# Multilayer part of a recommendation tower: layer two with the samples as rows, layer three on VectorE

## The chip, the cores and the metric

The kernel runs on one core of a Trainium2 chip. Its time is the device time of one execution in microseconds; below it, "span" is the time from the first to the last instruction of the profiled execution. TensorE is PE in the profile (its weight loads PEld), VectorE is DVE, ScalarE is ACT, GpSimd is POOL, SyncE is SP; SPq, ACTq are transfers issued by SP and ACT.

## The reference

For 1024 samples, 32 embeddings of 16 dimensions are looked up. Three layers of a cross network follow, whose sums over the 16 dimensions are concatenated with 16 dense features; a multilayer part with 512, 256 and 1 outputs ends the kernel:

```python
for W in (W0, W1, W2):
    xk = relu(einsum('bmd,bhd,mhk->bkd', x0, xk, W))
    outs.append(sum(xk, axis=2))
h = concatenate([z, dense_ctx], axis=1)          # 1024 x 208
h = maximum(h @ W_top1 + b_top1, 0.0)            # 1024 x 512
h = maximum(h @ W_top2 + b_top2, 0.0)            # 1024 x 256
y = h @ W_top3                                   # 1024 x 1
```

## The kernel before

There are 8 tiles of 128 samples, and each is worked in two halves of 8 dimensions (k = 0 and 1), so an operand is 128 x 1024 in float32. Tile 0 is written out, tiles 1 to 5 are a hardware loop on PE, DVE and ACT, tiles 6 and 7 are written out again. SP and POOL are written out throughout.

In each half, a cross layer is a set of elementwise products (DVE, `z_dve`, some on POOL, `z_pool`), each of which PE multiplies with weights into the accumulators `acc` (a *pair*: four matmuls). A DVE product multiplies a PSUM operand `xq` (the layer's input x1 or x2, copied there by ACT in natural order, NAT, and with halves swapped, SWP) with `x0b` from SBUF. Layer 1 (l1) has eight products per half, then come the two layer-0 products of the next half (`x_rot`), then layer 2 (l2) with eight products: three natural ones and four swapped ones on DVE, one on POOL. z_dve has five buffers.

SP's queue decides when operands arrive: the next `x0b` (eight transfers of 512 KB) is issued when the last l2 product of the half is made (`l2_made`, `pool_made`), the layer-0 operands when the last layer-0 product is made. POOL issues the embedding gathers of later tiles, twelve or so behind its l1 products and two behind its l2 product.

The multilayer part of tile t-1 is spread over tile t; its values lie in the PSUM tile `psm`. Half 0: PE sums over the dimensions (L757, L760) and computes layer one (L769), ACT adds bias and relu (L581) to `h1`, laid out with hidden units as rows and samples as columns. Half 1: PE computes layer two (`mlp2`, L777: weights stationary, `h1` moving, 8 matmuls of 128 columns), ACT makes `h2` (`h2_out`, L587: bias and relu) behind its x2 and first x1 copies, and PE computes layer three (`mlp3`, L784: two matmuls with one column of weights) ahead of the last l2 pair. ACT copies the row of 128 results (`y_out`, L595) and writes it out (L597) ahead of its natural copy of x1. Ahead of the transposes of new embeddings in the l2 pairs (L748), PE waits for `h2_relu`, since they overwrite `psm`. For tile 7 the chain runs behind everything else.

At the start, ACT loads `wt2` into a POOL buffer and reorders it into `wt2_s` (L664), behind the like copies of `wt1`; POOL waits for these copies (`mlp_ordered`).

Of the kernel before, what the change touches and what calls it, by code (L numbers as in the profile page):

```python
# [25 lines left out]
def cin_tower(nc, dense_t, ids, tables, w0, w1, w2, wt1, bt1, wt2, bt2, wt3, out):  # L26
# [113 lines left out]
    with ExitStack() as ctx:  # L140
# [36 lines left out]
        wt2_in = z_pool[:, 2, 0, 0:JC1 * F2].rearrange("p (c j) -> p c j", j=F2)  # L177
        wt1_s = [sb(f"wt1_{i}", [wt1_rows[i], JC1, P]) for i in range(2)]
        wt2_s = sb("wt2_s", [P, JC1, JC2, P])
        wt3_s = sb("wt3_s", [P, JC2])  # L180
        bt1_s = sb("bt1_s", [P, JC1])
        bt2_s = sb("bt2_s", [P, JC2])
# [5 lines left out]
        h2 = sb("h2", [P, JC2, P])  # L188
        y_row = sb("y_row", [1, P])
# [48 lines left out]
        h2_relu = sem("h2_relu")  # L238
        y_done = sem("y_done")
        y_copied = sem("y_copied")  # L240
# [101 lines left out]
        def _(pool):  # L342
# [37 lines left out]
            pool.wait_ge(mlp_ordered, 3)  # L380
# [17 lines left out]
        def _(dve):  # L398
# [33 lines left out]

            def body(t):
                first_tile = isinstance(t, int) and t == 0
                for k in range(2):
# [12 lines left out]
                    for i, (v, j) in enumerate(l2_dve(blk(t, k))):  # L448
                        cin_pair(2, t, k, v, j, 3 + v)
                        if k == 1 and i == 4:  # L450
                            add_relu(1, t)
# [25 lines left out]
            add_relu(2, TILES - 1)  # L477

        @block.scalar
        def _(act):  # L480
# [103 lines left out]
            def h2_out(t):  # L584
                act.wait_ge(h2_done, t + 1)
                for jc in range(JC2):
                    ins = nc.scalar.activation(h2[:, jc, :], psm[:, P * jc:P * jc + P], ACT.Relu,  # L587
                                               bias=bt2_s[:, jc:jc + 1])
                ins.then_inc(h2_relu, 1)

            def y_out(t):
                act.wait_ge(y_done, t + 1)
                if not (isinstance(t, int) and t == 0):
                    act.wait_ge(out_written, 16 * t)
                nc.scalar.copy(y_row[0:1, :], psm[0:1, 0:P]).then_inc(y_copied, 1)  # L595
                act.wait_ge(y_copied, t + 1)
                act.dma_start(bass.AP(out.tensor, t * P, [[P, 1], [1, P]]), y_row[0:1, :]).then_inc(out_written, 16)  # L597

            def body(t):
                first_tile, last_tile = isinstance(t, int) and t == 0, isinstance(t, int) and t == TILES - 1  # L600
                more = not isinstance(t, int) or t + 2 < TILES
                for k in range(2):
# [55 lines left out]
            act.dma_start(bt2_s[:, :], bt2.rearrange("(p c) -> p c", p=P)).then_inc(mlp_in, 16)  # L658
# [20 lines left out]
            h2_out(TILES - 1)  # L679
# [3 lines left out]
        def _(pe):  # L683
# [89 lines left out]
            def mlp2(t):  # L773
                pe.wait_ge(h1_relu, JC1 * (t + 1))
                for jc in range(JC2):
                    for c in range(JC1):
                        ins = nc.tensor.matmul(psm[:, P * jc:P * jc + P], wt2_s[:, c, jc, :],  # L777
                                               h1[:, c, :], start=c == 0, stop=c == JC1 - 1)
                ins.then_inc(h2_done, 1)

            def mlp3(t):
                pe.wait_ge(h2_relu, t + 1)
                for c in range(JC2):
                    ins = nc.tensor.matmul(psm[0:1, 0:P], wt3_s[:, c:c + 1], h2[:, c, :],  # L784
                                           start=c == 0, stop=c == JC2 - 1)
                ins.then_inc(y_done, 1)
# [99 lines left out]
```

## Time and profile before

| | |
|---|---|
| runs | 761.61, 758.33, 766.94 us, median 761.61 |
| profiled execution | 757.69 us |
| its span | 755.9 us |
| PE busy | 624.0 us (83%) |
| DVE busy | 551.1 us (73%) |
| ACT busy | 352.8 us (47%) |
| POOL busy | 468.9 us (62%) |

The shares are means over three parts: a start of some 80 us that waits for embeddings, the loop with gathers in it, and the tiles behind it. What a change in one part is worth is read from that part's timeline. The granted TensorE clock is 0.975 of full speed over the span, and 1.00 in the stretches shown below.

### The profile page before, as it was taken

The numbers are of one execution on the slowest core, as the hardware profiler recorded it, in microseconds if no ns is written. First come the engines' busy times: TensorE is split into PE (matmuls) and PEld (weight loads), VectorE is DVE, ScalarE is ACT, GpSimd is POOL, SyncE is SP. The second block draws the span as 40 slices with busy tenths as digits, with TensorE's granted clock in tenths as the row PEclk, the third lists the DMA queues.
The fourth block names the chain that finished last, engine by engine and source line by source line (L and its number), as shares of the span: only waits on it lengthen the run. The fifth ranks groups of instructions, "written<-read, shape, count | busy, mean of one in ns | idle before, by whom it ended". The sixth has DMA issues, their size and how long they took to land. (4 is left out here: it accounts for less than half of the span.)

```text
span 755.9 us, 8919 instructions
## 1 busy us (share of the span) xinstructions
PE 624.0 (83%) x3096; PEld 242.4 (32%) x3096; DVE 551.1 (73%) x273; ACT 352.8 (47%) x660; POOL 468.9 (62%) x325
## 2 busy tenths in 40 slices
PE   0035786569889898989899899989898999999977
PEld 0012221123233334333343324333433243434324
DVE  1002695539687887969696979879696989899962
ACT  0100564036192836545381818273554656556451
POOL 6778267859677585858495876858585625252420
PEclk9998798879999999999999999999999999999999
DMA  8559905953939488685868594967768487945000
GB/s 198 125 153 244 261 10 158 209 172 84 197 130 219 156 177 225 141 222 124 184 174 192 151 215 153 202 173 169 203 156 233 110 203 201 265 112 114 1 1 0
DMA packets 59320, 121.35 MB, mean 161 GB/s; under 512 B 15592, under 2 KB 32240, under 8 KB 59200
## 3 DMA queue, kind: packets, MB, share of 16 engines
q1 hardware_dynamic: 40336, 112.41, 59.5%
q10 hardware_dynamic: 10768, 6.53, 3.2%
q0 software_dynamic: 8192, 2.11, 2.8%
q8 instruction: 12, 0.20, 0.1%
q14 instruction: 12, 0.10, 0.0%
HBM read 116.82 MB, written 5.25 MB: 161 GB/s over the span
## 5 line engine op out<-in xcount | busy, mean ns | idle before, releaser
L403 DVE TENSOR_TENSOR z_dve<-xq,x0b 128x2048 f32<-128x2048 f32 x209 | 464.4, 2281 | 88.6 <-ACT xq L484 54.3
L704 PE MATMUL acc<-z_dve,w_cin 128*64 128x512 f32 x1672 | 385.4, 601 | 20.3 <-DVE z_dve L403 16.9
L360 POOL TENSOR_TENSOR z_pool<-x0b,xs 128x2048 f32<-128x2048 f32 x47 | 213.6, 4560 | 188.2 <-ACT xs L484 186.8
L344 POOL DMA_INDIRECT emb<-in_tbl_dram,ids_all x256 | 247.3, 966 | 74.0 <-issue 68.1
L704 PEld LDWEIGHTS acc<-z_dve,w_cin 128*64 128x64 f32 x1672 | 124.2, 138 | 245.6 <-issue 194.6
L484 ACT ACTIVATE xq<-acc 64x512 f32<-64x512 f32 x128 | 73.0, 570 | 231.8 <-remote 148.4
L492 ACT ACTIVATE xq<-acc 32x512 f32<-32x512 f32 x256 | 144.4, 564 | 3.4
L403 DVE TENSOR_TENSOR z_dve<-xq,x_rot 128x2048 f32<-128x2048 f32 x30 | 68.0, 2284 | 45.4 <-remote 31.8
L704 PE MATMUL acc<-z_pool,w_cin 128*64 128x512 f32 x376 | 89.4, 609 | 9.9 <-POOL z_pool L360 9.9
L704 PE MATMUL acc<-z_dve,w_sym 128*64 128x512 f32 x256 | 73.6, 600 | 23.6 <-issue 16.9
L484 ACT ACTIVATE xs<-acc 64x512 f32<-64x512 f32 x128 | 75.7, 591 | 2.7
L704 PEld LDWEIGHTS acc<-z_pool,w_cin 128*64 128x64 f32 x376 | 26.9, 140 | 63.6 <-issue 59.2
L704 PEld LDWEIGHTS acc<-z_dve,w_sym 128*64 128x64 f32 x256 | 20.1, 136 | 77.6 <-issue 64.3
L536 ACT COPY xq<-x_rep 128x512 f32<-128x512 f32 x30 | 16.6, 586 | 60.5 <-DVE z_dve L403 32.9
L741 PE MATMUL psm<-ident,emb 128*128 128x128 f32 x4 | 1.9, 468 | 45.8 <-DMA emb<-in_tbl_dram,ids_all 36.4
L403 DVE TENSOR_TENSOR z_dve<-x_rep,x_rot 128x2048 f32<-128x2048 f32 x2 | 4.6, 2291 | 43.6 <-issue 43.6
L790 PE MATMUL psm<-emb_t,ident 128*128 128x512 f32 x24 | 17.8, 883 | 10.0 <-issue 7.0
L719 PE MATMUL acc<-z_extra,w_extra 128*64 128x128 f32 x256 | 19.2, 278 | 5.2 <-issue 3.2
L543 ACT ACTIVATE zrelu<-acc 128x512 f32<-128x512 f32 x24 | 14.3, 598 | 15.9 <-remote 15.5
L719 PEld LDWEIGHTS acc<-z_extra,w_extra 128*64 128x64 f32 x256 | 16.5, 139 | 15.7 <-issue 12.2
L777 PE MATMUL psm<-h,wt_s 128*128 128x128 f32 x128 | 16.4, 281 | 1.2 <-ACT h L581 1.2
L748 PE MATMUL psm<-ident,emb 128*128 128x128 f32 x28 | 6.3, 309 | 12.0 <-ACT h L587 6.1
(41 smaller groups left out, 166.2 us busy)
## 6 DMA issues: line engine op xcount, KB each, us to landing
x0b<-x0t SPq DMA_DIRECT2D x120, 512.0 KB
x_rot<-x0t SPq DMA_DIRECT2D x64, 512.0 KB
x_rep<-x0t SPq DMA_DIRECT2D x16, 512.0 KB
emb<-in_tbl_dram,ids_all POOLq DMA_INDIRECT x256
x0b<-x0t SPq DMA_DIRECT2D x16, 256.0 KB
x0t<-emb_t ACTq DMA_DIRECT2D x28, 128.0 KB
w_cin<-in_L_rec_W_dram SPq DMA_DIRECT2D x16, 64.0 KB
x_lo<-x0t SPq DMA_DIRECT2D x16, 64.0 KB
```

The costliest lines, as they stand in the source:

```text
L344: nc.gpsimd.indirect_dma_start(out=emb[:, D * f:D * f + D], out_offset=None, in_=tables[f], in_offset=bass.IndirectOffsetOnAxis(ap=ids_all ...
L360: nc.gpsimd.tensor_tensor(z_pool[:, n % ZP_SLOTS, :, :], x0b[b % 2][:, 2 * j:2 * j + 2, :], xs[:, :].unsqueeze(1).broadcast_to([P, 2, N]), ...
L403: nc.vector.tensor_tensor(z_dve[:, base % Z_SLOTS, :, :], in0.unsqueeze(1).broadcast_to([P, 2, N]), in1, ALU.mult).then_inc(z_made, 1)
L484: ins = nc.scalar.activation(out_tile[K * half:K * half + K, NH * side:NH * side + NH], acc[l][K * side:K * side + K, :], ACT.Relu)
L492: ins = nc.scalar.activation(out_tile[Q * r:Q * r + Q, NH * side:NH * side + NH], acc[l][row:row + Q, :], ACT.Relu)
L536: ins = nc.scalar.copy(bank(k - 1, 2)[:, NH * side:NH * side + NH], x0_rep[:, NH * side:NH * side + NH])
L543: nc.scalar.activation(zrelu[l][:, :], acc[l][:, :], ACT.Relu).then_inc(zacc_set[l], 1)
L704: ins = nc.tensor.matmul(acc[l][K * side:K * side + K, :], weights[c], z[:, c, NH * side:NH * side + NH], start=start and c == 0, stop=sto ...
L719: ins = nc.tensor.matmul(acc[0][K * side:K * side + K, NE * e:NE * e + NE], w_extra[:, EXTRA // 2 * side + e, :], z_extra[:, :], start=Fal ...
L748: nc.tensor.transpose(psm[:, HALF + P * g:HALF + P * g + P], emb[:, c:c + P], ident[:, :]).then_inc(emb_transposed, 1)
L777: ins = nc.tensor.matmul(psm[:, P * jc:P * jc + P], wt2_s[:, c, jc, :], h1[:, c, :], start=c == 0, stop=c == JC1 - 1)
L790: nc.tensor.matmul(psm[:, :], ident[:, :], emb_t[:, :, :].rearrange("p g b -> p (g b)"), start=True, stop=True)
```

## The change

Layer two is turned round: `h1` is stationary and the weights move, so that the result has the samples as rows (128 x 256) in four matmuls of 256 columns. Bias, relu and layer three then lie along a row and go to DVE as three instructions: add a bias that was broadcast to all rows, relu and multiply with broadcast `wt3` in one instruction, and sum along the row. In the loop they stand behind the second, third and fourth l2 product of half 1. PE's `mlp3`, ACT's `h2_out` and the copy in `y_out` go; the output is a column, written as one element per partition. PE's transposes wait for the bias add (`h2_biased`), and so does the tile's end in the last two tiles. `wt2` is loaded straight into place, so the reordering copy goes; `bt2` and `wt3` are loaded as broadcasts of 128 KB each.

```diff
-        wt2_s = sb("wt2_s", [P, JC1, JC2, P])
-        wt3_s = sb("wt3_s", [P, JC2])
+        wt2_s = sb("wt2_s", [P, JC1, F2])
+        wt3_all = sb("wt3_all", [P, F2])
-        bt2_s = sb("bt2_s", [P, JC2])
+        bt2_all = sb("bt2_all", [P, F2])
...
-            pool.wait_ge(mlp_ordered, 3)
+            pool.wait_ge(mlp_ordered, 2)
...
+            def h2_bias(t):
+                dve.wait_ge(h2_done, t + 1)
+                nc.vector.tensor_tensor(h2[:, :], psm[:, 0:F2], bt2_all[:, :], ALU.add).then_inc(h2_biased, 1)
+
+            def y_multiply(t):
+                dve.wait_ge(h2_biased, t + 1)
+                nc.vector.scalar_tensor_tensor(y_terms[:, :], h2[:, :], 0.0, wt3_all[:, :], ALU.max,
+                                               ALU.mult).then_inc(y_multiplied, 1)
+
+            def y_add(t):
+                dve.wait_ge(y_multiplied, t + 1)
+                if not (isinstance(t, int) and t == 0):
+                    dve.wait_ge(out_written, 16 * t)
+                nc.vector.tensor_reduce(y_col[:, :], y_terms[:, :], AXIS_X, ALU.add).then_inc(y_made, 1)
...
                     for i, (v, j) in enumerate(l2_dve(blk(t, k))):
                         cin_pair(2, t, k, v, j, 3 + v)
+                        if k == 1 and i == 1 and first_tile is False:
+                            h2_bias(t - 1)
+                        if k == 1 and i == 2 and first_tile is False:
+                            y_multiply(t - 1)
+                        if k == 1 and i == 3 and first_tile is False:
+                            y_add(t - 1)
...
-            def h2_out(t):
-                act.wait_ge(h2_done, t + 1)
-                for jc in range(JC2):
-                    ins = nc.scalar.activation(h2[:, jc, :], psm[:, P * jc:P * jc + P], ACT.Relu,
-                                               bias=bt2_s[:, jc:jc + 1])
-                ins.then_inc(h2_relu, 1)
-
             def y_out(t):
-                act.wait_ge(y_done, t + 1)
-                if not (isinstance(t, int) and t == 0):
-                    act.wait_ge(out_written, 16 * t)
-                nc.scalar.copy(y_row[0:1, :], psm[0:1, 0:P]).then_inc(y_copied, 1)
-                act.wait_ge(y_copied, t + 1)
-                act.dma_start(bass.AP(out.tensor, t * P, [[P, 1], [1, P]]), y_row[0:1, :]).then_inc(out_written, 16)
+                act.wait_ge(y_made, t + 1)
+                act.dma_start(bass.AP(out.tensor, t * P, [[1, P], [1, 1]]), y_col[:, :]).then_inc(out_written, 16)
...
-                    elif not first_tile:
-                        h2_out(t - 1)
...
-            act.dma_start(wt2_in, wt2.rearrange("(p c) j -> p c j", p=P)).then_inc(mlp_in, 16)
-            act.dma_start(wt3_s[:, :], wt3.rearrange("(p c) o -> p (c o)", p=P)).then_inc(mlp_in, 16)
+            act.dma_start(wt2_s[:, :, :], wt2.rearrange("(p c) j -> p c j", p=P)).then_inc(mlp_in, 16)
+            act.dma_start(wt3_all[:, :], bass.AP(wt3.tensor, 0, [[0, P], [1, F2]])).then_inc(mlp_in, 16)
...
-            nc.scalar.copy(wt2_s[:, :, :, :],
-                           wt2_in.rearrange("p c (f j) -> p c j f", j=JC2)).then_inc(mlp_ordered, 1)
...
             def mlp2(t):
+
                 pe.wait_ge(h1_relu, JC1 * (t + 1))
-                for jc in range(JC2):
-                    for c in range(JC1):
-                        ins = nc.tensor.matmul(psm[:, P * jc:P * jc + P], wt2_s[:, c, jc, :],
-                                               h1[:, c, :], start=c == 0, stop=c == JC1 - 1)
+                for c in range(JC1):
+                    ins = nc.tensor.matmul(psm[:, 0:F2], h1[:, c, :], wt2_s[:, c, :], start=c == 0, stop=c == JC1 - 1)
                 ins.then_inc(h2_done, 1)
-
-            def mlp3(t):
-                pe.wait_ge(h2_relu, t + 1)
-                for c in range(JC2):
-                    ins = nc.tensor.matmul(psm[0:1, 0:P], wt3_s[:, c:c + 1], h2[:, c, :],
-                                           start=c == 0, stop=c == JC2 - 1)
-                ins.then_inc(y_done, 1)
...
-                                pe.wait_ge(h2_relu, t)
+                                pe.wait_ge(h2_biased, t)
                             transpose_half(t + 2, 0)
-                        if i == 6 and k == 1 and not first_tile:
-                            if more:
-                                pe.wait_ge(emb_copied, 2 * (t + 1) + 1)
-                            mlp3(t - 1)
```

DVE in the loop, half 1, from the second to the fourth l2 product, before (REGISTER_ALU and ISA are register and wait instructions):

```order
L402 REGISTER_ALU [waits x2_nat_ready,x0b_in_1_0]
L403 TENSOR_TENSOR z_dve<-xq,x0b 128x2048 [waits z_used]
L402 REGISTER_ALU [waits x2_nat_ready,x0b_in_1_1]
L403 TENSOR_TENSOR z_dve<-xq,x0b 128x2048 [waits z_used]
L402 REGISTER_ALU [waits x2_swp_ready,x0b_in_1_0]
L403 TENSOR_TENSOR z_dve<-xq,x0b 128x2048 [waits z_used]
```

The same place now:

```order
L402 REGISTER_ALU [waits x2_nat_ready,x0b_in_1_0]
L403 TENSOR_TENSOR z_dve<-xq,x0b 128x2048 [waits z_used]
L435 TENSOR_TENSOR h<-psm,bt_all 128x256 [waits h2_done]
L402 REGISTER_ALU [waits x2_nat_ready,x0b_in_1_1]
L403 TENSOR_TENSOR z_dve<-xq,x0b 128x2048 [waits z_used]
L439 SCALAR_TENSOR_TENSOR y_terms<-h,wt_all 128x256 [waits h2_biased]
L402 REGISTER_ALU [waits x2_swp_ready,x0b_in_1_0]
L403 TENSOR_TENSOR z_dve<-xq,x0b 128x2048 [waits z_used]
L445 REGISTER_ALU [waits y_multiplied]
L446 TENSOR_REDUCE y_col<-y_terms 128x1 [waits out_written]
```

Bias add and multiply have come in front of the first swapped product, the sum behind it; the wait for layer two's end (`h2_done`) is now on DVE.

PE in the loop, half 1, the end of the l2 pairs, before:

```order
L733 REGISTER_ALU
L704 MATMUL acc<-z_dve,w_cin 64x512 [waits z_made]
L704 MATMUL acc<-z_dve,w_cin 64x512 x3
L829 REGISTER_ALU
L784 MATMUL psm<-h,wt_s 1x128 [waits h2_relu,emb_copied]
L784 MATMUL psm<-h,wt_s 1x128
L733 REGISTER_ALU
L704 MATMUL acc<-z_dve,w_cin 64x512 [waits z_made]
L704 MATMUL acc<-z_dve,w_cin 64x512 x3
L852 REGISTER_ALU [waits y_copied]
```

The same place now:

```order
L741 REGISTER_ALU
L712 MATMUL acc<-z_dve,w_cin 64x512 [waits z_made]
L712 MATMUL acc<-z_dve,w_cin 64x512 x3
L741 REGISTER_ALU
L712 MATMUL acc<-z_dve,w_cin 64x512 [waits z_made]
L712 MATMUL acc<-z_dve,w_cin 64x512 x3
L832 REGISTER_ALU
L849 REGISTER_ALU [waits emb_copied]
```

Layer three is gone from between the last two pairs, and the wait for the embeddings' copy has moved to the end of the tile.

## Rows read from the trace of the kernel before

**Rows 1.** Busy time by stretch: length, then each engine busy, clock, DMA share, GB/s.
```profile
495.58:536.81 41.23, 36.26 (x179) 13.38 (x177) 32.52 (x17) 21.53 (x41) 29.30 (x20) 1.00 0.76 185
...
651.25:686.30 35.05, 34.75 (x180) 12.86 (x177) 32.29 (x17) 20.89 (x38) 14.07 (x4) 1.00 0.74 187
```

**Rows 2.** Timeline of SP's queue: start, length, queue, line, what, count.
```profile
555.27 4.03 SPq L282 DMA_DIRECT2D x0b<-x0t  x8
...
597.07 3.42 SPq L282 DMA_DIRECT2D x0b<-x0t  x6
```

**Rows 3.** Busy time by stretch, columns as in rows 1, around the stall.
```profile
572.00:575.00 3.00, 2.70 (x15) 0.80 (x11) 0.01 (x1) 0.00 (x0) 2.52 (x4) 1.00 1.06 209
575.00:578.00 3.00, 1.45 (x5) 0.50 (x6) 2.28 (x1) 0.00 (x0) 0.55 (x1) 1.00 0.39 69
```

**Rows 4.** Timeline of DVE; in brackets the idle time before, and its releaser.
```profile
574.99 2.29 DVE L403 TENSOR_TENSOR z_dve<-xq,x_rot 128x2048 f32<-128x2048 f32 x1 [3.77 <-remote]
580.52 6.69 DVE L403 TENSOR_TENSOR z_dve<-xq,x0b 128x2048 f32<-128x2048 f32 x3 [3.24 <-ACT xq L484]
587.56 4.49 DVE L403 TENSOR_TENSOR z_dve<-xq,x0b 128x2048 f32<-128x2048 f32 x2 [0.36 <-ACT xq L492]
...
592.57 8.87 DVE L403 TENSOR_TENSOR z_dve<-xq,x0b 128x2048 f32<-128x2048 f32 x4
```

**Rows 5.** Timeline of PE in the stall and behind it.
```profile
574.95 1.28 PE L704 MATMUL acc<-z_dve,w_sym 128*64 128x512 f32 x3 [0.30 <-issue]
...
580.51 2.05 PE L777 MATMUL psm<-h,wt_s 128*128 128x128 f32 x16
```

**Rows 6.** Timeline of ACT, the first copy of x2.
```profile
578.01 2.31 ACT L484 ACTIVATE xq<-acc 64x512 f32<-64x512 f32 x4 [12.84 <-remote]
```

**Rows 7.** The chain that ended last: start, length, what.
```profile
670.12 0.53 PE psm L784 x4
...
686.15 2.21 DVE z_dve L403
...
741.70 0.53 PE psm L784 x4
742.22 1.89 PE acc L704 x8
...
752.79 0.02 ACT h L587
...
754.10 0.26 ACT y_row L595
```

**Rows 8.** Groups by line: shapes, count, busy, mean ns of one, idle before.
```profile
L463 DVE TENSOR_TENSOR w_sym<-w_sym,z_pool 128x256 f32<-128x256 f32 x1 | 0.4, 417 | 0.0
L456 DVE TENSOR_REDUCE extra_mask<-ident 128x8 f32<-128x128 f32 x1 | 0.4, 369 | 0.0
```

**Rows 9.** Timeline of PE, l2 pairs of tile 5, half 1.
```profile
590.59 0.43 PE L748 MATMUL psm<-ident,emb 128*128 128x128 f32 x2 [1.39 <-ACT h L587]
...
597.97 0.60 PE L784 MATMUL psm<-h,wt_s 128*1 128x128 f32 x4
598.50 1.94 PE L704 MATMUL acc<-z_dve,w_cin 128*64 128x512 f32 x8
```

**Rows 10.** Timeline of ACT at the start, behind the weight copies.
```profile
27.76 0.27 ACT L554 COPY emb_t<-psm 128x128 f32<-128x128 f32 x1 [6.03 <-PE psm L741]
```

**Rows 11.** Timeline of DVE, the first layer-0 product, both inputs in SBUF.
```profile
58.52 2.29 DVE L403 TENSOR_TENSOR z_dve<-x_rep,x_rot 128x2048 f32<-128x2048 f32 x1 [42.50 <-issue]
```

**Rows 12.** Timeline of POOL beside it.
```profile
58.71 2.93 POOL L344 DMA_INDIRECT emb<-in_tbl_dram,ids_all  x1 [0.30 <-issue]
```

**Rows 13.** Timeline of POOL beside the l2 products of tile 5, half 1.
```profile
582.83 4.54 POOL L360 TENSOR_TENSOR z_pool<-x0b,xs 128x2048 f32<-128x2048 f32 x1 [7.29 <-ACT xs L484]
587.53 0.98 POOL L344 DMA_INDIRECT emb<-in_tbl_dram,ids_all  x1 [0.15 <-issue]
...
589.89 9.06 POOL L360 TENSOR_TENSOR z_pool<-x0b,xs 128x2048 f32<-128x2048 f32 x2
```

More of the change, by code:

```diff
@@ L176, in cin_tower @@
         wt1_in = [z_pool[0:wt1_rows[i], 1, i, 0:F1] for i in range(2)]
-        wt2_in = z_pool[:, 2, 0, 0:JC1 * F2].rearrange("p (c j) -> p c j", j=F2)
         wt1_s = [sb(f"wt1_{i}", [wt1_rows[i], JC1, P]) for i in range(2)]
-        wt2_s = sb("wt2_s", [P, JC1, JC2, P])
-        wt3_s = sb("wt3_s", [P, JC2])
+        wt2_s = sb("wt2_s", [P, JC1, F2])
+        wt3_all = sb("wt3_all", [P, F2])
         bt1_s = sb("bt1_s", [P, JC1])
-        bt2_s = sb("bt2_s", [P, JC2])
+        bt2_all = sb("bt2_all", [P, F2])
         ids_all = sb("ids_all", [P, TILES, M], I32)
@@ L187, in cin_tower @@
         h1 = sb("h1", [P, JC1, P])
-        h2 = sb("h2", [P, JC2, P])
-        y_row = sb("y_row", [1, P])
+        h2 = sb("h2", [P, F2])
+        y_terms = sb("y_terms", [P, F2])
+        y_col = sb("y_col", [P, 1])
         acc = [ps(f"acc{i}", [P, NH]) for i in range(3)]
@@ L237, in cin_tower @@
         h2_done = sem("h2_done")
-        h2_relu = sem("h2_relu")
-        y_done = sem("y_done")
-        y_copied = sem("y_copied")
+        h2_biased = sem("h2_biased")
+        y_multiplied = sem("y_multiplied")
+        y_made = sem("y_made")
         def x0b_ready(t, s, j):
@@ L477, in _ @@
             add_relu(2, TILES - 1)
+            h2_bias(TILES - 1)
+            y_multiply(TILES - 1)
+            y_add(TILES - 1)
         @block.scalar
@@ L654, in _ @@
             act.dma_start(wt1_in[1], wt1[2 * K:3 * K + DENSE, :]).then_inc(mlp_in, 16)
-            act.dma_start(wt2_in, wt2.rearrange("(p c) j -> p c j", p=P)).then_inc(mlp_in, 16)
-            act.dma_start(wt3_s[:, :], wt3.rearrange("(p c) o -> p (c o)", p=P)).then_inc(mlp_in, 16)
+            act.dma_start(wt2_s[:, :, :], wt2.rearrange("(p c) j -> p c j", p=P)).then_inc(mlp_in, 16)
+            act.dma_start(wt3_all[:, :], bass.AP(wt3.tensor, 0, [[0, P], [1, F2]])).then_inc(mlp_in, 16)
             act.dma_start(bt1_s[:, :], bt1.rearrange("(p c) -> p c", p=P)).then_inc(mlp_in, 16)
-            act.dma_start(bt2_s[:, :], bt2.rearrange("(p c) -> p c", p=P)).then_inc(mlp_in, 16)
+            act.dma_start(bt2_all[:, :], bass.AP(bt2.tensor, 0, [[0, P], [1, F2]])).then_inc(mlp_in, 16)
             move_first_tile(0, 1)
@@ L678, in _ @@
             h1_out(TILES - 1)
-            h2_out(TILES - 1)
             y_out(TILES - 1)
@@ L833, in body @@
                             mlp1(t - 1)
-                        else:
-                            pe.wait_ge(y_copied, t)
-                    elif k == 1:
-                        pe.wait_ge(emb_copied, 3)
+                    if k == 1:
+                        if more:
+                            pe.wait_ge(emb_copied, 2 * (t + 1) + 1)
+                        else:
+                            pe.wait_ge(h2_biased, t)
             pe.wait_ge(ident_ready, 1)
@@ L849, in _ @@
             pe.wait_ge(mlp_in, 6 * 16)
-            pe.wait_ge(mlp_ordered, 3)
+            pe.wait_ge(mlp_ordered, 2)
             body(0)
@@ L858, in _ @@
             mlp2(TILES - 1)
-            mlp3(TILES - 1)
 N_TABLES = 32
```

## The prediction

> **What bounds the kernel now.** I read the busy time in two stretches first, then the SyncE queue, then each engine's timeline over the same 45 us, and the chain last. From the first copy of x2 in half 1 to that of the next half (the stretch with layers two and three in it) it is 41.23 us in the loop (tiles 1 to 5) and 35.05 us in tile 6, written out behind it; TensorE (PE) is busy 36.26 and 34.75 us of these, VectorE (DVE) 32.52 and 32.29 [rows 1]. So in the loop PE has 5.0 us to spare in this stretch, behind it 0.3.
>
> Why the loop is longer is read from DVE and the SyncE queue. SyncE issues the 4 MB load of `x0b` as soon as DVE has made the last l2 product: at 555.27 and 597.07 [rows 2]. While that load and the embedding gathers run, the DMA engines are full (share 1.06 in 572 to 575 us, then 0.39) [rows 3]. DVE begins the second layer-0 product only at 574.99, after 3.77 us idle, "remote" [rows 4]; PE restarts at 574.95, with idle time that names no wait [rows 5]; ScalarE (ACT), 12.84 us idle, begins the first copy of x2 at 578.01 [rows 6]. From issue to that copy it is 22.74 us (555.27 to 578.01). Then DVE goes on: copy 2.31, products from 580.52, the last ends at 592.57 + 2.20 + 2.28 = 597.05, and the next `x0b` is issued at 597.07 [rows 2, 4, 6]. I read a ring: load (about 22 us), copy, seven products, next load. What holds the engines until the load is nearly through, the rows don't say; but the ring has no TensorE work of the multilayer part in it, and all l2 products of DVE.
>
> Behind the loop it is otherwise: the chain goes through PE, with layer three at 670.12 (0.53) in it, and at 686.15 over one DVE product (2.21) [rows 7].
>
> **The change, part by part.** DVE gets three instructions per tile between l2 products. *Bias add*, 128x256: the nearest row is the 128x256 add of L463, 0.417 us [rows 8]. Instructions overlap on DVE: three products of 2.28 take 6.69, that is 2.20 apart [rows 4], so an instruction costs about 0.08 less than it lasts: 0.34. *Relu and multiply*, also 128x256: 0.34. *Sum*, 256 to 1: the reduction of 128 elements took 0.369 [rows 8]; bounds 0.29 and, at twice the length, 0.66; I take 0.42, near the 256-element add. Together 1.10.
>
> Part of it is hidden. Before, the fourth product (first swapped one) waited 0.36 for ACT's swapped copy, plus the overlap of 0.08 that was lost there: 0.44 [rows 4]. The bias add and the multiply stand ahead of that wait: 0.68 - 0.44 = 0.24 late. The sum stands behind it and hides nowhere: 0.42. So the last l2 product, and with it `x0b`, is 0.66 us late per tile; bounds 0.53 (short sum) and 0.90 (long sum), or 1.1 where nothing is hidden.
>
> The new wait, on `h2_done`, has all later products queued behind it. Layer two on PE began at 580.51 and took 2.05, to 582.56 [rows 5]; the bias add stands behind the second product, at 580.52 + 4.40 = 584.92. It doesn't wait. Layer two itself streams as many columns as before (8 x 256 for 16 x 128): between 1.8 and 2.1 us, I take 0.1 less.
>
> PE loses layer three, from 597.97 to the next pair at 598.50: 0.5 us; and the 1.39 us wait of the transposes at 590.59 for ACT's h2, since the bias add is done at 585.34 [rows 9]. In the loop this gain is covered by PE's stalls ahead of the next load's end. ACT loses h2, the y copy and its wait for layer three; its next copy waits for DVE's last product anyway. The dropped weight copy at the start lies in front of 6.03 us in which ACT waited for PE [rows 10]: nothing, and two 128 KB loads more go with it, beside the first gathers; from nothing to 1 us, and I take nothing. The output is written as 128 pieces of 4 bytes; in the tiles nobody waits for it.
>
> *The sum.* Tiles 1 to 4, where another loop half follows with its load: 4 x 0.66 = +2.6. Tile 5, behind which halves without gathers follow: between the transposes (590.59 + 0.43) and layer three at 597.97 lie four pairs, 6.95 us [rows 9]. They now begin when the first swapped product is ready, at 587.56 + 2.28 + 0.24 = 590.08, and end at 597.03; the last pair waits for the last product, 597.05 + 0.66 = 597.71, instead of beginning at 598.50: -0.8. Tile 6: the chain leaves PE at 686.15 for a DVE product [rows 7], and if DVE has no gap ahead of it, that product ends 0.66 later: +0.7. Tile 7: the last pair begins at 742.22, right behind layer three, which began at 741.70 [rows 7]; without layer three 0.5 earlier, with DVE as the bound up to 0.7 later: +0.2. End: layer two 0.1 less; then three dependent DVE instructions, 3 x 0.42 and about 0.04 between them, 1.4, for the 1.57 between 752.79 and 754.36 [rows 7]; the output's 128 pieces give back about 0.3 (from nothing to 1). About 0.
>
> In all +2.7 us on the profiled execution's 757.69 (span 755.9): **760.4**. That execution is 3.9 below the median of 761.61; on the median the same sum gives 764.3. I predict 762, between.
>
> **A rule against the change.** In the loop every DVE product has one input in PSUM; the multiply has both in SBUF, as the two products of the first layer 0 have. Beside the first of these, at 58.52, a gather on POOL took 2.93 us [rows 11, 12]; beside loop products it takes 0.98 [rows 13]. POOL's product ends at 587.37, its next gather starts at 587.53 [rows 13]; the multiply comes to the head at 580.52 + 6.60 + 0.34 = 587.46, between the two. If it is first, POOL's gather and the products behind it (from 589.89) come up to 0.4 late; the first is then ready at 589.89 + 4.53 + 0.4 = 594.8, and PE takes it up only behind the last pair of this half (598.50 on). If the gather is first, the multiply could wait up to 0.98. I take nothing and keep 1.0 per tile as the upper end. The Trainium skill, "SBUF — State Buffer", section "Who interferes with whom", says that a VectorE instruction with two SBUF inputs and a GpSimd instruction that reads SBUF exclude each other, and that whichever issues first holds the port to its end. The trace agrees for VectorE first (the gather of 2.93); no row shows GpSimd first. By that rule the sum stays 760.4 with the multiply first, and is about 765 with the gather first.
>
> **Rivals.** *PE sets the pace in the loop as well (faster).* For it: behind the loop PE is busy 34.75 of 35.05. Each of tiles 1 to 5 would then gain what PE loses, 0.5 + 1.39 + 0.1 = 2.0, and tiles 6 and 7 keep their +0.9: 757.7 - 10 + 0.9 = 748.6. Against it: DVE and ACT stand still together with PE, and all three go on only when the load is nearly through. A shift of the stall itself by the earlier PE would fall here too.
>
> *The multiply falls behind the gather (slower).* 1.0 us in each of the five loop tiles, and the tile-5 gain is lost: 757.7 + 2.7 + 5 = 765.4, with the long sum (+0.24 x 6) 766.8. It decides at 0.07 us: the multiply at 587.46, the gather at 587.53.
>
> *The load's end, not its start, is fixed by the gathers.* Then the loop's 2.6 falls away: 757.8. For it: the gathers' start hangs on POOL's products, not on DVE's last one. Against it: the 22 us from the issue on.
>
> **Numbers.** Forecast 0.55 (own range 757 to 765), PE pace 0.18, gather in front 0.17, gathers fix the end 0.10. A difference of about 1% is what a measurement of this kernel can tell from none: the four executions at hand spread from 757.69 to 766.94. Against the kernel before, the forecast and the third rival lie within 1%; PE pace gives -1.2%, counted as faster; gather in front gives +1.0 to +1.2%, counted as slower, and so is 0.03 of the forecast, where nothing of the three instructions is hidden. Faster 0.18, same 0.62, slower 0.20. The range takes both rivals' times, moved halfway to the median as the prediction is (750 and 768), and 2 to 3 us more at each end for the spread of the runs: 748 to 771.
>
> **What would show it.** The three DVE rows at about 0.42 us each; the first swapped product 7.28 us behind the first l2 product instead of 7.04; the next `x0b` 17.2 behind it instead of 16.55; loop halves again 22.7 us from `x0b` to the copy of x2; no wait of the transposes for h2. It is wrong if the loop half with the new work is shorter than before (then PE or the stall's place counted), if the multiply or the first gather beside it shows a late start by 1 us, or if DVE waits for `h2_done`.

## The result, and the profile after

The changed kernel takes 765.78 us (median of 26 executions, 764.83 to 774.76), the kernel before 758.25 in the same comparison (757.49 to 766.94): ratio 1.0104, 95% interval 1.0083 to 1.0125. So it is slower by 1.0%. The forecast was 762.0 and a difference within 1%; the time lies inside the range of 748 to 771, but the forecast saw no clear change, and the interval here lies clear above 1. The profiled execution took 765.34 us with a span of 763.5, against 757.69 and 755.9 before: 7.6 us to find.

I began at the end, because there the two traces part. The first two fences are timelines of ACT and DVE of the changed kernel from layer one of the last tile on (start, length, engine, line, what, and in brackets the idle time before and its releaser).

```profile
749.97 1.14 ACT L605 ACTIVATE h<-psm,bt_s 128x128 f32<-128x128 f32 x4 [2.14 <-PE psm L777]
754.57 0.34 ACTq L610 DMA_DIRECT2D out_dram<-y_col  x1
```

```profile
753.20 0.42 DVE L435 TENSOR_TENSOR h<-psm,bt_all 128x256 f32<-128x256 f32 x1 [7.90 <-PE psm L785]
753.66 0.42 DVE L439 SCALAR_TENSOR_TENSOR y_terms<-h,wt_all 128x256 f32<-128x256 f32 x1
754.12 0.42 DVE L446 TENSOR_REDUCE y_col<-y_terms 128x1 f32<-128x256 f32 x1
```

The output is issued at 754.57. Before, it was issued at 754.39, behind a copy that began at 754.10 [rows 7]. So up to the last transfer the change has cost 0.18 us in all. The next fences show what comes after. Of the kernel before, ACT's issue of the output, and then, from the rows of line 140 (the end of the program), the branch with which SP leaves its last wait (min/median/max ns, first to last start).

```profile
754.39 0.23 ACTq L597 DMA_DIRECT2D out_dram<-y_row  x1
```

```profile
L140 SPq COMPARE_BRANCH  x1: 33/33/33, 755.5 to 755.5; - x1
```

Of the changed kernel, the same row of line 140, the busy time of the stretch behind the issue (columns as in [rows 1]), and three lines of the DMA view of 754.5 to 763 us.

```profile
L140 SPq COMPARE_BRANCH  x1: 33/33/33, 763.1 to 763.1; - x1
```

```profile
755.00:763.00 8.00, 0.00 (x0) 0.00 (x0) 0.00 (x0) 0.00 (x0) 0.00 (x0) 0.53 0.01 0
```

```profile
DMA  0000300000000000000000000000000000000000
DMA packets 144, 0.00 MB, mean 0 GB/s; under 512 B 144, under 2 KB 144, under 8 KB 144
q10 hardware_dynamic: 144, 0.00, 0.9%
```

SP leaves its last wait (below: the output is seen) 1.1 us after the issue before, and 8.5 us after it now. In the 8 us between, the five engines are idle (the five 0.00 are PE, PEld, DVE, ACT and POOL), and so nearly are the DMA engines (share 0.01). The first row of the DMA view gives their busy share in tenths, in 40 slices of 0.21 us: only the fifth, at about 755.4, shows more than 0, and from 756 on the share is 0.00. So the 144 packets (128 pieces of 4 B and 16 more) are recorded as over about 7 us before the wait ends. That is 7.4 of the 7.6 us. The Trainium skill, "DMA: Bandwidth & Descriptors", section "Anatomy of one DMA — SWDGE (gpsimd) path", says of a transfer on GpSimd's path that its semaphore can't be raised until the target memory has confirmed the last byte. This transfer was issued by ScalarE; the trace agrees as far as it can, with the packets gone and the wait on for 7 us, but no row shows what the wait is for.

Now the part that I had worked out at length. The rows of DVE, SP, POOL and ACT in tile 5, half 1, answer to [rows 2, 4, 6, 13].

```profile
581.33 4.49 DVE L403 TENSOR_TENSOR z_dve<-xq,x0b 128x2048 f32<-128x2048 f32 x2 [3.27 <-ACT xq L508]
585.73 0.41 DVE L435 TENSOR_TENSOR h<-psm,bt_all 128x256 f32<-128x256 f32 x1
586.06 2.28 DVE L403 TENSOR_TENSOR z_dve<-xq,x0b 128x2048 f32<-128x2048 f32 x1
588.26 0.41 DVE L439 SCALAR_TENSOR_TENSOR y_terms<-h,wt_all 128x256 f32<-128x256 f32 x1
588.59 2.28 DVE L403 TENSOR_TENSOR z_dve<-xq,x0b 128x2048 f32<-128x2048 f32 x1
590.79 0.41 DVE L446 TENSOR_REDUCE y_col<-y_terms 128x1 f32<-128x256 f32 x1
```

```profile
556.10 4.00 SPq L282 DMA_DIRECT2D x0b<-x0t  x8
598.42 1.74 SPq L282 DMA_DIRECT2D x0b<-x0t  x4
```

```profile
583.65 4.55 POOL L360 TENSOR_TENSOR z_pool<-x0b,xs 128x2048 f32<-128x2048 f32 x1 [7.26 <-ACT xs L508]
588.35 1.18 POOL L344 DMA_INDIRECT emb<-in_tbl_dram,ids_all  x1
...
590.81 9.07 POOL L360 TENSOR_TENSOR z_pool<-x0b,xs 128x2048 f32<-128x2048 f32 x2
```

```profile
578.82 2.31 ACT L508 ACTIVATE xq<-acc 64x512 f32<-64x512 f32 x4 [12.82 <-remote]
```

The three new DVE rows last 0.41 each, the bias add has no idle time ahead of it, and the next `x0b` is issued 17.09 us behind the first l2 product (581.33 to 598.42), where it was 16.55 before: 0.54 late. Yet the halves of the loop are hardly longer. The windows from first copy of x2 to first copy of x2, as in [rows 1]:

```profile
496.29:537.63 41.34, 37.51 (x175) 12.98 (x176) 36.67 (x21) 20.67 (x37) 29.55 (x20) 0.99 0.75 178
651.20:686.49 35.29, 34.46 (x168) 11.97 (x164) 32.89 (x19) 20.02 (x36) 14.06 (x4) 1.00 0.74 185
```

Where the 7.6 us came, by the first copy of x2 (ACT timelines of both kernels):

| up to | before | after | late | added here | predicted here |
|---|---|---|---|---|---|
| tile 1, half 0 | 207.21 | 207.58 | 0.37 | +0.37 | 0 |
| tiles 1 to 4, to tile 5 half 1 | 578.01 | 578.82 | 0.81 | +0.44 | +2.6 |
| tile 5, to tile 6 half 0 | 614.74 | 614.68 | -0.06 | -0.87 | -0.8 |
| tile 6, to tile 7 half 0 | 686.30 | 686.49 | 0.19 | +0.25 | +0.7 |
| rest, to the issue of the output | 754.39 | 754.57 | 0.18 | -0.01 | about -0.1 |
| output seen by SP | 755.5 | 763.1 | 7.6 | +7.4 | +0.3 |

### The profile page after: what moved, and what is told of

It is laid out like the page before. It is cut to its first block, busy times and chain, and to the rows that moved or that the text cites. A ratio compares the mean times of both kernels' runs of the same rounds, so it can differ in the third digit from the quotient of the medians.

```text
span 763.5 us, 8721 instructions
## 1 busy us (share of the span) xinstructions
PE 624.2 (82%) x3000; PEld 236.3 (31%) x3000; DVE 558.2 (73%) x297; ACT 344.9 (45%) x635; POOL 469.4 (61%) x325
## 4 chain that ended last, share of the span: by engine, by line
POOL 27%; issue 26%; PE 17%; DVE 14%; another core or an unknown queue 8%; ACT 6%; DVEq 1%; DMA 1%; ACTq 0%; POOLq 0%
PE acc L712 15%; POOL emb L344 15%; DVE z_dve L403 13%; POOL z_pool L360 12%; ACT xq L516 2%; ACT xq L508 2%; ACT xs L508 1%; PE psm L777 1%; DVE zacc L430 0%; POOL z_extra L367 0%; DMA ids_all<-in_ids_dram 0%; DVEq L402 0%; DVE y_col L446 0%; PE psm L785 0%
## 5 line engine op out<-in xcount | busy, mean ns | idle before, releaser
L712 PEld LDWEIGHTS acc<-z_dve,w_cin 128*64 128x64 f32 x1672 | 122.3, 139 | 263.5 <-issue 193.9
L712 PE MATMUL acc<-z_pool,w_cin 128*64 128x512 f32 x376 | 91.0, 617 | 10.5 <-POOL z_pool L360 10.5
L712 PE MATMUL acc<-z_dve,w_sym 128*64 128x512 f32 x256 | 76.6, 627 | 25.1 <-issue 19.2
L749 PE MATMUL psm<-ident,emb 128*128 128x128 f32 x4 | 1.9, 467 | 46.5 <-DMA emb<-in_tbl_dram,ids_all 26.9
L785 PE MATMUL psm<-wt_s,h 128*128 128x256 f32 x64 | 16.0, 392 | 1.2 <-ACT h L605 1.2
```

Source lines behind the costliest of these rows:

```text
L712: ins = nc.tensor.matmul(acc[l][K * side:K * side + K, :], weights[c], z[:, c, NH * side:NH * side + NH], start=start and c == 0, stop=sto ...
L785: ins = nc.tensor.matmul(psm[:, 0:F2], h1[:, c, :], wt2_s[:, c, :], start=c == 0, stop=c == JC1 - 1)
```

## The experiments

The theory (A): the wait behind the output's pieces is the whole loss. The rival (B): the loop lost something, through the ring or through GpSimd. Beside it I wanted to know why the ring cost so little (+0.44 in tiles 1 to 4, for +2.6).

**The last tile's scores as one row.** One matmul turns the column, one copy brings it to SBUF, and one piece leaves.

```diff
-            y_out(TILES - 1)
+            act.wait_ge(y_turned, 1)
+            nc.scalar.copy(y_row[0:1, :], psm[0:1, 0:P]).then_inc(y_copied, 1)
+            act.wait_ge(y_copied, 1)
+            act.dma_start(bass.AP(out.tensor, (TILES - 1) * P, [[P, 1], [1, P]]), y_row[0:1, :]).then_inc(out_written, 16)
...
+            pe.wait_ge(y_made, TILES)
+            nc.tensor.matmul(psm[0:1, 0:P], y_col[:, :], ident[:, :], start=True, stop=True).then_inc(y_turned, 1)
```

> The changed kernel, but the last tile's 128 scores are turned from a column into a row (one matmul against the identity, one ScalarE copy of 1x128) and leave in one piece of 512 B. Theory A (the loss is the wait for the last output's 128 pieces of 4 B, 8.49 us from issue to seen where before it was 1.09): that wait goes back to about 1.1, the turn costs 0.5 to 0.8, so some 6.5 to 7 us less than the changed kernel, within 1 us of before. Rival B (the loss sits in the loop: VectorE's 0.66 us per tile through the ring, or the GpSimd gathers behind the multiply): no more than 1 us less than the changed kernel, still about 1% above before.

758.56 us against 758.16 of the kernel before, ratio 1.0011 (0.9983 to 1.0039). The 1.0% is gone; against the changed kernel's 765.78 of the first comparison it is 7.2 us, a little more than expected. From the timeline of ACT, and line 140 on SP's queue:

```profile
754.54 0.26 ACT L692 COPY y_row<-psm 1x128 f32<-1x128 f32 x1 [3.89 <-PE psm L863]
754.82 0.49 ACTq L694 DMA_DIRECT2D out_dram<-y_row  x1
```

```profile
L140 SPq COMPARE_BRANCH  x1: 33/33/33, 755.9 to 755.9; - x1
```

Issue to seen is 1.1 us again. All three VectorE instructions are still in every tile of this kernel, so rival B falls as the cause of the 1.0%.

**All scores in one transfer at the end.** The sum of tile t goes to column t of a 128x8 tile; one matmul, one copy and one transfer of 8 pieces of 512 B follow the last tile.

```diff
-                nc.vector.tensor_reduce(y_col[:, :], y_terms[:, :], AXIS_X, ALU.add).then_inc(y_made, 1)
+                nc.vector.tensor_reduce(y_cols[:, bass.ds(t, 1)], y_terms[:, :], AXIS_X, ALU.add).then_inc(y_made, 1)
...
+            act.dma_start(bass.AP(out.tensor, 0, [[P, TILES], [1, P]]), y_rows[:, :]).then_inc(out_written, 16)
```

> The changed kernel, but each tile's scores stay in one column of a 128x8 tile, and one matmul against the identity, one copy and one transfer of 8 pieces of 512 B bring them out at the end. Theory A: as the run with the last row alone, so 6.5 to 7 us less than the changed kernel and within 1 us of before; the in-loop transfers that fall away hid anyway and give nothing. Rival B: at most 1 us less than the changed kernel. If the in-loop pieces cost something too, up to 1 us below the run with the last row alone.

758.50 us, ratio 0.9995 (0.9969 to 1.0020). No different from the run above: the pieces of tiles 0 to 6 cost nothing that shows, within these intervals of some 2 us. This is the best form of the change that I found, and it is level with the kernel before.

**The column alone, on the kernel before.**

```diff
             y_out(TILES - 1)
+            act.dma_start(bass.AP(scratch, 0, [[1, P], [1, 1]]), h2[:, 0, 0:1]).then_inc(out_written, 16)
```

> The kernel before, with one more transfer at its end behind the output: a column of 128 pieces of 4 B into 512 B of scratch. Theory A: the end is seen some 8 us after this issue, so 7 to 8 us above before, without any of VectorE's new work. Rival C (the long wait belongs to the changed kernel's end, for instance to the VectorE result that the transfer reads, not to the pieces): under 1.5 us above before.

765.02 us, ratio 1.0075 (1.0049 to 1.0101), 6.9 above before.

```profile
756.85 0.36 ACTq L682 DMA_DIRECT2D scratch<-h  x1
```

```profile
L140 SPq COMPARE_BRANCH  x1: 33/33/33, 764.5 to 764.5; - x1
```

7.65 us from issue to seen, with none of the change's VectorE work, and with data that ScalarE made: C (the wait belongs to the changed kernel's end, not to the pieces) falls, and the price belongs to the write.

**Only 32 pieces.**

```diff
+                if isinstance(t, int) and t == TILES - 1:
+                    act.dma_start(bass.AP(out.tensor, t * P, [[1, Q], [1, 1]]), y_col[0:Q, :]).then_inc(out_written, 16)
```

> The changed kernel, but the last tile's output transfer takes only the first 32 partitions, 32 pieces of 4 B (the last 96 scores are left out). Theory P (each small piece costs time of its own, some (8.49 - 1.09) / 128 = 0.058 us): from issue to seen about 1.1 + 32 x 0.058 = 2.9 us. Theory F (a fixed cost of a transfer that writes less than a line): about 8.5 us again.

One execution, in which the last 96 scores are left out, on the chip of the 771.85 us below: from 764.26 to 768.7, 4.4 us, between the 2.9 of P and the 8.5 of F. Neither theory is right as it stands; hence the next run. (A kernel whose last column alone went to memory 512 B apart gave no result; the sixth write below is that write.)

**Ten kinds of write, one after the other.** The engines stand still while they run. It was executed once, and each write is in it twice.

```diff
+            for i, (src, dst) in enumerate(writes + writes):
+                act.dma_start(bass.AP(scratch, 0, dst), src, allow_slow_non_contiguous=True).then_inc(written, 16)
+                act.wait_ge(written, 16 * i + 16)
```

> The kernel that writes all scores in one transfer of 8 rows, and behind it, with nothing else running, ten writes into scratch memory one after the other, each awaited before the next is issued, the ten twice over: (1) 128 pieces of 4 B side by side, (2) 8, (3) 32, (4) 64 of these, (5) 128 of 4 B each 64 B apart, (6) 128 of 4 B each 512 B apart, (7) 128 of 64 B side by side, (8) 128 of 512 B, (9) one of 512 B, (10) one of 4 B. Only the time from one issue to the next is read. Theory P (each piece under a line costs its time where it falls into the same 512 B as its neighbours): (1) 7 to 9 us, (2) to (4) rising with their count, (6) and (8) to (10) 1.5 to 3. Theory E (each small piece costs its time wherever it goes): (5) and (6) 7 to 9 as well, (8) and (9) 1.5 to 3. Theory F (a fixed cost of small writes): (1) to (7) and (10) all about 8.

The issues of the first ten, and the eleventh, from ACT's timeline (start, length of the issue):

```profile
758.01 0.36 ACTq L704 DMA_DIRECT2D scratch<-y_cols  x1
765.59 0.30 ACTq L704 DMA_DIRECT2D scratch<-y_cols  x1
766.84 0.32 ACTq L704 DMA_DIRECT2D scratch<-y_cols  x1
772.17 0.53 ACTq L704 DMA_DIRECT2D scratch<-y_cols  x1
780.74 0.35 ACTq L704 DMA_DIRECT2D scratch<-y_cols  x1
782.18 0.34 ACTq L704 DMA_DIRECT2D scratch<-y_cols  x1
783.62 0.33 ACTq L704 DMA_DIRECT2D scratch<-y_terms  x1
785.04 0.33 ACTq L704 DMA_DIRECT2D scratch<-y_terms  x1
786.60 0.24 ACTq L704 DMA_DIRECT2D scratch<-y_rows  x1
787.71 0.24 ACTq L704 DMA_DIRECT2D scratch<-y_cols  x1
788.76 0.35 ACTq L704 DMA_DIRECT2D scratch<-y_cols  x1
```

Each start less the one before is what a write costs from issue to the end of the wait. First pass and second pass:

| write | us |
|---|---|
| 128 pieces of 4 B side by side (512 B in all) | 7.58, 7.77 |
| 8 of these | 1.25, 1.17 |
| 32 of these | 5.33, 5.19 |
| 64 of these | 8.57, 8.88 |
| 128 of 4 B, each 64 B from the next | 1.44, 1.43 |
| 128 of 4 B, each 512 B from the next | 1.44, 1.44 |
| 128 of 64 B side by side | 1.42, 1.42 |
| 128 of 512 B | 1.56, 1.55 |
| one of 512 B | 1.11, 1.10 |
| one of 4 B | 1.05, about 1.1 |

Neither the number nor the size of the pieces costs by itself: 128 of 4 B take 1.44 us when they lie 64 B apart. What costs is many pieces of 4 B that lie side by side. E and F fall, and of the three theories P comes nearest. But the cost doesn't rise with the count as P says (64 pieces take longer than 128), and eight side by side are cheap. How small the shared stretch of memory must be stays open too: distances between 4 and 64 B were not run, and at 64 B apart only eight pieces fall into the same 512 B, as few as were cheap side by side. Why, these runs don't show.

The Trainium skill, "DMA: Bandwidth & Descriptors", section "Specifications", gives 512 B as the least transfer for full rate, and says that below it the DMA engine reads, modifies and writes. As a rule on the size of a piece alone it would make pieces of 4 B and 64 B dear wherever they lie. Measured, they are not: 1.42 to 1.44 us against 1.55 to 1.56 for pieces of 512 B. Here the measurement decides: pieces of 4 B are dear when packed side by side.

**VectorE late, on the kernel before.** Two memsets of a spare tile among the l2 products of half 1.

```diff
+                        if k == 1 and i in (1, 3) and first_tile is False:
+                            nc.vector.memset(spare[i // 2][:, :], 0.0)
```

> The kernel before, with two 128x576 memsets of a spare tile put among VectorE's products of layer two in the second half of every tile from tile 1 on, an estimated 0.3 to 0.6 us each by the 0.42 us of a 128x256 sum, so 0.6 to 1.2 late per tile, as much as the change's 0.54 or more. Ring theory (the x0b issue that is late comes back in full as the next load, as in the prediction): four times the delay in tiles 1 to 4, +2.4 to +4.8 us, and with tiles 5 to 7 up to +8. Gather theory (the GpSimd gathers set when the halves of tiles 1 to 4 are released): under +0.2 us per tile in tiles 1 to 4, only tiles 5 to 7 show the delay, in all +0 to +3.

759.43 us, ratio 1.0010 (0.9992 to 1.0028): at most 2.1 us, where the ring asks for 4 x 0.65 = 2.6 in tiles 1 to 4 alone and more behind them. A memset takes 0.54, and the next `x0b` goes out 19.71 us after the half's first copy of x2 (581.37 to 601.08) where it was 19.06 (578.01 to 597.07): 0.65 late, as much as I had forecast for the change. What becomes of it is seen in the half behind, in SP's queue and ACT's timeline of the kernel before and of this one:

```profile
514.63 0.32 SPq L282 DMA_DIRECT2D x0b<-x0t  x1
```

```profile
518.70 4.16 SPq L283 DMA_DIRECT2D x0b<-x0t  x8
```

```profile
540.17 2.31 ACT L487 ACTIVATE xq<-acc 64x512 f32<-64x512 f32 x4 [10.57 <-remote]
```

From issue to the copy of x2 it was 22.18 before (514.63 to 536.81); now it is 21.47 (518.70 to 540.17). Counted from the half's own first copy, the load is issued 0.65 later, and the next copy does not come later (498.99 to 540.17, 41.18 us; before 41.23). The halves with memsets in tiles 1 and 2 say the same (41.25 and 41.23, before 41.15 and 41.12). So the load's issue doesn't time that copy. Both halves of tile 3 are longer in this trace (41.96 and 42.80), the one without memsets too; it is of an execution 3.3 us above the run's median.

**GpSimd late, on the kernel before.** One memset between the products and the gathers of nine halves.

```diff
                     multiply(1, b, j)
+                if 3 <= b <= 11:
+                    nc.gpsimd.memset(spare[:, :], 0.0)
                 gather_later(g, g + n1)
```

> The kernel before, with one 128x1152 memset of a spare tile on GpSimd between the products and the gathers of nine halves (tile 1's second to tile 5's second), an estimated 0.8 to 2.5 us each by the 4.54 us of a 2048-element product. Gather theory (GpSimd's row of products and gathers sets the length of these halves, the next copy of x2 comes 3.4 us behind the last gather's start): each half longer by the memset, so nine times it, +7 to +22 us. Ring theory (the x0b load is what ends last): under +2 in all.

Ratio 0.9986 (0.9960 to 1.0012): nothing. But the kernel before itself took 771.85 us on that chip, not 758. Its halves were not profiled there, so what made it slow is open. The traces at hand from that chip bear on it: with the memsets eight of the nine halves take 42.3 to 42.5 us, as on the faster chip below, and one takes 45.68; the changed kernel with 32 pieces, which has no memset, takes 41.4 to 41.7 in six of nine and 42.4 to 44.7 in three. So single long halves are part of it, and the comparison there can't tell the memsets' cost. I ran it again.

> The kernel before with the nine GpSimd memsets (1.06 us each in the first such run) once more, since the chip of that run took 772 us for the kernel before and not 758. Gather theory: 9 x 1.06, so +8 to +11 us where the kernel before takes 758; where it takes 772, because another stall already makes its halves longer, under +2 as the first time. Ring theory: under +2 in either case.

On a chip where the kernel before takes 758.02 it took 767.75: ratio 1.0116 (1.0062 to 1.0169), 9.7 us for nine memsets of 1.06. POOL's row, and the copies of x2 on ACT:

```profile
557.47 9.09 POOL L361 TENSOR_TENSOR z_pool<-x0b,xs 128x2048 f32<-128x2048 f32 x2
566.50 1.06 POOL L389 MEMSET spare<- 128x1152 f32 x1
567.71 0.99 POOL L345 DMA_INDIRECT emb<-in_tbl_dram,ids_all  x1 [0.15 <-issue]
...
584.37 0.94 POOL L345 DMA_INDIRECT emb<-in_tbl_dram,ids_all  x1 [0.30 <-issue]
```

```profile
503.46 2.31 ACT L487 ACTIVATE xq<-acc 64x512 f32<-64x512 f32 x4 [13.97 <-remote]
545.57 2.31 ACT L487 ACTIVATE xq<-acc 64x512 f32<-64x512 f32 x4 [12.15 <-PE acc L707]
587.88 2.31 ACT L487 ACTIVATE xq<-acc 64x512 f32<-64x512 f32 x4 [13.94 <-remote]
```

The halves are 42.11 and 42.31 long, where they were 41.23 and 41.20 (495.58, 536.81, 578.01), and the copy comes 3.51 us after the start of the last gather (584.37 to 587.88). What GpSimd loses, the half loses in full. VectorE's 0.65 is lost in slack, GpSimd's 1.06 is not: it is GpSimd's row, products and gathers, that sets the pace here, as the third rival had it for the gathers.

**The loop written out.** In the kernel with one transfer, the hardware loops of VectorE, ScalarE and TensorE over tiles 1 to 5 are written out tile by tile (shown for VectorE).

```diff
-            with dve.Fori(1, TILES - 2) as t:
-                body(t)
-            body(TILES - 2)
+            for t in range(1, TILES - 1):
+                body(t)
```

> The kernel that writes all scores in one transfer, with the hardware loop over tiles 1 to 5 on VectorE, ScalarE and TensorE written out tile by tile. If the loop has no part in the stalls: within 1% of before. If the late signals of TensorE in tiles 1 to 5 belong to the loop: the halves with gathers fall from 41.2 towards 38 to 40.

758.63 us, ratio 0.9989 (0.9964 to 1.0015). DVE of the looped kernel and of this one, in the same half, and this one's copy of x2:

```profile
529.22 2.28 DVE L406 TENSOR_TENSOR z_dve<-xq,x_rot 128x2048 f32<-128x2048 f32 x1
536.54 2.29 DVE L406 TENSOR_TENSOR z_dve<-xq,x_rot 128x2048 f32<-128x2048 f32 x1 [5.04 <-remote]
```

```profile
529.14 4.48 DVE L406 TENSOR_TENSOR z_dve<-xq,x_rot 128x2048 f32<-128x2048 f32 x2
```

```profile
537.05 2.31 ACT L508 ACTIVATE xq<-acc 64x512 f32<-64x512 f32 x4 [10.62 <-remote]
```

In the loop VectorE stood 5.04 us ahead of its second layer-0 product; written out, it doesn't stand there at all and ends at 533.62 instead of 538.83. (Ahead of the same product of the next half, the wait is 1.77 instead of 3.72.) The copy of x2 is no earlier (537.05; 536.82 in the looped kernel). The idle time of VectorE in [rows 4], on which I had built the ring, was cover, not cause.

**Less for GpSimd to do.** Three kernels, all on the form with one transfer. First: one of its two layer-one products per half on VectorE, with 4 and 2 product slots instead of 5 and 3.

```diff
-        return (3,) if b == 0 else (0, 1)
+        return (3,) if b == 0 else (0,)
...
-Z_SLOTS = 5
-ZP_SLOTS = 3
+Z_SLOTS = 4
+ZP_SLOTS = 2
```

> The kernel that writes all scores in one transfer at the end, with one of the two layer-one products of GpSimd (4.54 us of its time) moved to VectorE (2.20 us) in every half from the first tile's second on; the slots of VectorE's products go from 5 to 4 and those of GpSimd's from 3 to 2, since their numbers per tile must divide. Gather theory: the halves with gathers shrink from 41.2 by up to 4.5 until TensorE's 36.3 binds, 10 halves by 3 to 4.5, so 715 to 730 us. If another thing holds these halves (the load, or TensorE's late signals): no gain, 755 to 765. Four slots instead of five could cost some of it in the halves without gathers.

807.57 us, on the chip that took 771.85 for the kernel before: ratio 1.046 (1.0409 to 1.0512), a miss. DVE now waits 9.49 us, by the trace for TensorE to free a slot:

```profile
521.27 2.29 DVE L406 TENSOR_TENSOR z_dve<-xq,x0b 128x2048 f32<-128x2048 f32 x1 [9.49 <-PE acc L711]
```

Second: the same move in the written-out form, with 5 and 3 slots.

> As the one written out, and one of GpSimd's two layer-one products of each half (4.55 us there, 2.20 on VectorE) goes to VectorE, with the 5 and 3 product slots of before. Gather theory with nothing else behind it: halves with gathers at 37 to 40 instead of 41.2, so 725 to 750 us. If the slower run with 4 slots showed the stall and not the slots, the halves stay at 45 to 47 and the time at 800 or above.

758.64 us, ratio 0.9994 (0.9971 to 1.0017), also a miss of 725 to 750. Halves of 40.95 and 44.97 us (493.88, 534.83, 579.80): GpSimd's last gather now starts 13.43 and 14.94 us behind the `x0b` issue, over 4 us sooner (18.33 and 19.46), but VectorE stands 6.67 us, for nothing that the profile names, ahead of its last two layer-one products, and these end last:

```profile
571.43 4.49 DVE L405 TENSOR_TENSOR z_dve<-xq,x0b 128x2048 f32<-128x2048 f32 x2 [6.67 <-remote]
```

The equal time hides two differences. Tile 1's first copy of x2 comes 7.8 us sooner (199.47 for 207.23 in the written-out kernel), and from there to the last one it takes 528.7 us for 515.4, in a profiled execution that took 764.07, 5.4 above the run's median.

Third: only GpSimd's small product (0.46 us; 0.28 on VectorE) goes to VectorE, in the written-out form.

```diff
+                        nc.vector.tensor_tensor(z_extra[:, :], x0_lo[:, :], x0_hi[:, :], ALU.mult).then_inc(ze_made, 1)
...
-                if b < LAST:
-                    extra(b + 1)
```

> The written-out kernel with one output transfer, and the small product of each half (128x128, 0.46 us on GpSimd, an estimated 0.2 on VectorE) moved from GpSimd to VectorE, right behind the layer-zero products, where the written-out kernel's VectorE ends 3 to 5 us before the next copy of x2 comes. Gather theory: the halves with gathers are 0.46 and its gap of 0.15 shorter each, ten times 0.5 to 0.6, so 5 to 6 us below the written-out kernel, 752 to 754. Ring theory (VectorE's work in the half sets its length): 0.2 longer each, +2. If the load or TensorE's late signals stand right behind the gathers: within 1 us of before.

758.56 us, ratio 0.9999 (0.9988 to 1.0010): nothing. The last gather starts 0.36 earlier (17.97 behind `x0b` instead of 18.33), and the copy of x2 comes where it came (21.64 instead of 21.58). So GpSimd's row sets the pace of these halves when it gets longer, but something else ends close behind it: taking from GpSimd alone gave nothing in these three runs. What that is, they leave open; TensorE's issue gaps are the nearest candidate, and were not tried.

## Why the prediction was wrong, by its steps

**The step that failed** is the term "the output's 128 pieces give back about 0.3 (from nothing to 1)". It measured 7.4: 8.5 us from issue to seen for 1.1. The mechanism was named, at the right place, but neither the 0.3 nor its upper bound rested on a row or a working: the kernel before has no write of small pieces side by side that anything waits for. The runs showed in its place that a column of 4-byte pieces packed side by side takes 7.6 to 8.5 us to be seen, and the same pieces 64 B apart 1.44. Turned into a row, the output puts the changed kernel back at 1.0011 (0.9983 to 1.0039) of the time before.

That the time still lies in the range is in part luck. The range was made wide for two rivals, and neither took place. The 765.4 of the gather in front is all but the measured 765.34, and none of its five delays of 1.0 happened. The 762 stood 1.6 above the sum because the median then at hand, 761.61 of three executions, lay above the 758.25 of 26.

**The ring**, 4 x 0.66 = +2.6, was the second miss, in the other direction: +0.44. VectorE's share was sized well (0.54 late measured, 0.66 forecast, bounds 0.53 to 1.1). The chain behind it was not there: a later load did not make a later copy of x2. The third rival, "the load's end is fixed by the gathers", had 0.10 and was nearer for the loop, though it is GpSimd's row rather than the load that sets the copy. Against it I had held "the 22 us from the issue on"; that number is about the same in each half (22.18 and 22.74), as VectorE and GpSimd both start from ScalarE's copies of x2, and a constant distance is no proof of cause. For what the loop did lose, the multiply beside the gather is a candidate: the gather takes 1.18 for 0.98 [rows 13], and GpSimd's next products start 7.16 us behind its last one instead of 7.06. Per tile that is 0.1, and tiles 1 to 4 added 0.44. No run measured it alone; the kernel with one transfer has the same longer gather (1.18 to 1.19) in four of its five loop tiles and shows none of the loss: from 207.36 to 577.99 it takes 370.63 us, before 370.80 (207.21 to 578.01). So the 0.44 is not explained.

**The multiply behind the gather**, 0.17: did not happen. The multiply began at 588.26, the gather at 588.35, so VectorE was first and GpSimd paid the 0.2, as the forecast had it for that order. The other order came up in later runs, and the multiply didn't wait there. The gather and the multiply of the kernel with one transfer, in tile 4, half 1:

```profile
505.22 0.98 POOL L347 DMA_INDIRECT emb<-in_tbl_dram,ids_all  x1 [0.16 <-issue]
505.39 0.41 DVE L442 SCALAR_TENSOR_TENSOR y_terms<-h,wt_all 128x256 f32<-128x256 f32 x1
```

Both last as long as alone, and the next product starts at 505.72, 0.33 behind the multiply as always; eight more such pairs in these runs read the same. So this rival's price, up to 0.98 for the multiply, was wrong as well, whichever came first. What the Trainium skill, "SBUF — State Buffer", section "Who interferes with whom", says of the two, that they exclude each other, agrees with the rows where VectorE is first (the gather 1.18 for 0.98). Where the gather is first it would have the multiply wait; measured, it doesn't, and here the measurement decides.

**PE sets the pace in the loop**, 0.18: no. PE lost layer three and its wait for h2, and none of the halves with the new work in tiles 1 to 4 became shorter (41.15, 41.12, 41.21 and 41.23 us before, 41.30, 41.24, 41.21 and 41.34 now). Only that of tile 5 did, by 0.87, where the sum had 0.8.

**What held.** Bias add, multiply and sum at 0.41 each (forecast 0.42, 0.42, and 0.50 with the overlap). The bias add doesn't wait for layer two in the loop. First swapped product 7.26 us behind the first l2 product (forecast 7.28); `x0b` 17.09 (17.2). Tile 5 -0.87 (-0.8); from tile 7 to the issue of the output -0.01 (about -0.1). Tile 6 did not: +0.25 for +0.7. Up to that issue the changed kernel was 0.18 us late, where the sum said 2.4.

## What to carry to other kernels

Price the last transfer by itself: the same pieces cost nothing that showed in the earlier tiles, but at the end the program waits until the write is reported done. A column of 4-byte results written side by side to memory took 7.6 to 8.5 us where a row took 1.1; a matmul against the identity and a copy, about 0.7 us, turn the one into the other. And to say which of several engines that wait together sets a loop's pace, make each of them late in turn: a memset on VectorE and one on GpSimd told here what rows alone had told wrongly, once both ran on chips where the kernel before takes 758 us.

## What the runs showed that was not expected

Pieces of 4 B were dear only packed side by side: 128 in 512 B take 7.6 us, the same 128 at 64 B from each other 1.44. The cost isn't in order of their number: 8 take 1.2, 32 take 5.3, 64 take 8.7, 128 take 7.7. Nothing of it shows in the packets, which are over about 7 us before the wait ends; it shows only as an empty stretch ahead of the last semaphore.

VectorE's idle time of 5 us ahead of a layer-0 product was there in the hardware loop and gone when the loop was written out (in the next half it fell from 3.72 to 1.77), and the time was the same.

A gather that began 0.17 us ahead of the multiply with two SBUF inputs did not hold it up, while the multiply, when it began first, made the gather 0.2 us longer.
